# Low parts of the second- and first-layer weights made on VectorE instead of GpSimd in the first chunk

## The diff under test

Five subtractions (`w2_lo` pieces 0, 1, 2 and `w1_lo` pieces 2, 3, each 128 x 1024) go from GpSimd's stream to VectorE's. `w1_lo` piece 1 was on VectorE already, piece 0 stays on GpSimd. On ScalarE the splits `w1_split(3)` and `w2_split(1)` trade places.

```diff
 scalar, first_chunk():
                 router_score(0)
-                w1_split(3)
+                w2_split(1)
                 hidden_hi(1, 0, True)
                 nonlinear(2, 0)
                 nonlinear(3, 0)
                 scaled_hi(1, 1)
                 hidden_hi(2, 0, True)
-                w2_split(1)
+                w1_split(3)
 vector, first_chunk():
                 w1_low(1)
                 hidden(0, 0, True)
                 logits(0)
+                w2_low(0)
                 hidden(1, 0, True)
                 ranks(0)
                 hidden(2, 0, True)
+                w1_low(2)
                 gates(0, True)
                 hidden(3, 0, True)
                 scaled_lo(1, 1)
+                w2_low(1)
                 for u in range(SU, U):
                     hidden(u, 0, True)
+                    if u == SU:
+                        w1_low(3)
                     if u == MOD_AT:
                         residual(1, 1)
                         logits(1)
                     if u == MOD_AT + 2:
                         ranks(1)
+                        w2_low(2)
+            def w2_low(j):
+                dve.wait_ge(w2_hi_done[j], 1)
+                V.tensor_tensor(w2_lo[:, j], w2_sb[:, j], f32(w2_hi[:, j]), ALU.subtract).then_inc(w2_lo_done[j], 1)
 gpsimd, first_chunk():
-                w2_low(0)
-                w1_low(2)
-                low(0, 0)
-                low(1, 0)
-                w1_low(3)
-                low(2, 0)
-                w2_low(1)
-                for u in range(3, U):
+                for u in range(U):
                     low(u, 0)
-                    if u == MOD_AT:
-                        w2_low(2)
```

More of the change, by code:

```diff
@@ L771, in low @@
                                 ALU.subtract).then_inc(lo_done[r], 1)
[L773 to L779, removed]
-            def first_chunk():
-                w2_low(0)
-                w1_low(2)
-                low(0, 0)
-                low(1, 0)
-                w1_low(3)
-                low(2, 0)
-                w2_low(1)
-                for u in range(3, U):
+            def first_chunk():
+                for u in range(U):
                     low(u, 0)
-                    if u == MOD_AT:
-                        w2_low(2)
             def chunk(k, par, last=False):
```

## The computation

```python
# layer 0: modulated projection, with a residual
out = einsum('bsi,io->bso', x * ys[:, None, :], weight) * d[:, None, :]
x = x + out
# layer 1: shared expert plus the two best of eight routed experts
shared_out = (silu(x @ sw1.T) * (x @ sw3.T)) @ sw2.T
s = sigmoid(x @ router_w.T + t_bias)
_, topk_idx = top_k(s + router_bias, 2)
s_sel = take_along_axis(s, topk_idx, axis=1)
denom = sum(s_sel, axis=1)
gates = where(denom > EPS, s_sel / (denom + EPS), 0.5)
combine = sum(gates[:, :, None] * one_hot(topk_idx, 8), axis=1)
H = gelu(einsum('nd,ehd->enh', x, rw1))
O = einsum('enh,edh->end', H, rw2)
x = x + (shared_out + einsum('end,ne->nd', O, combine)) / 3
```

## The kernel as it stood

| | |
|---|---|
| time, median of 3 runs | 362.46 us (361.95 to 364.54) |
| the profiled execution's own time | 362.47 us |
| its span | 360.7 us |
| TensorE busy | 349.3 us (97%) |
| VectorE busy | 218.7 us (61%) |
| GpSimd busy | 144.9 us (40%) |
| ScalarE busy | 164.2 us (46%) |
| TensorE busy, 15 to 25 us | 10.00 of 10 us |
| TensorE busy, 25 to 30 us | 3.34 of 5 us |
| TensorE busy, 40 to 45 us | 3.12 of 5 us |
| VectorE `comb_s` (L628), router of chunk 0, then of chunk 1 | 2.35 us, then 0.19 us |
| granted TensorE clock | full in all slices |

### Profiler output for the unedited kernel

The page is one execution under the profiler, slowest core; times in us unless marked ns, Lnnn a source line. Parts: engine busy times, 40 slices in busy tenths (PEclk is TensorE's granted clock), DMA queues, the critical chain, the costliest instruction groups (busy, mean ns, idle before and its releaser), DMA issues.

```text
span 360.7 us, 4657 instructions
## 1 busy us (share of the span) xinstructions
PE 349.3 (97%) x1600; PEld 277.6 (77%) x1600; DVE 218.7 (61%) x408; ACT 164.2 (46%) x280; POOL 144.9 (40%) x108
## 2 busy tenths in 40 slices
PE   7889799999999999999999999999999999999996
PEld 6667577878887888878888788887888788888884
DVE  4899597759455692566735685545936559234223
ACT  5753565355371454524552454614546154525331
POOL 1574464124632245314551245413454135523551
PEclk9999999999999999999999999999999999999999
DMA  7700701700431005310331104310041101411001
GB/s 259 313 0 3 288 5 60 291 2 1 176 118 58 0 16 162 116 58 0 100 123 77 52 0 155 137 58 0 2 174 58 58 0 40 151 44 61 0 0 59
DMA packets 9597, 29.55 MB, mean 82 GB/s; under 512 B 1392, under 2 KB 2288, under 8 KB 9584
## 3 DMA queue, kind: packets, MB, share of 16 engines
q1 hardware_dynamic: 9008, 28.97, 21.8%
q10 hardware_dynamic: 576, 0.43, 0.4%
HBM read 25.07 MB, written 4.33 MB: 81 GB/s over the span
## 4 chain that ended last, share of the span: by engine, by line
PE 85%; DVE 9%; DMA 3%; issue 1%; ACT 1%; SPq 0%; DVEq 0%; ACTq 0%
PE first_ps L247 15%; PE first_ps L252 15%; PE first_ps L248 15%; PE out_ps L252 11%; PE out_ps L248 11%; PE out_ps L247 11%; DVE hid L655 2%; PE x_ps L247 2%; PE x_ps L248 2%; PE x_ps L252 2%; DMA comb_b<-comb_rows 1%; PE x_ps L296 1%; DMA w_sb<-in_w_dram 1%; DVE above L602 1%; DVE comb_s L628 1%
## 5 line engine op out<-in xcount | busy, mean ns | idle before, releaser
L770 POOL TENSOR_TENSOR hid_lo<-hid,hid_hi 128x512 fp32r<-128x512 f32 x95 | 129.3, 1364 | 198.1 <-ACT hid_hi L469 198.1
L247 PE MATMUL first_ps<-x_hi,w_hi 128*128 128x512 f32 x256 | 101.9, 398 | 3.3 <-DVE nonlin L643 2.2
L248 PE MATMUL first_ps<-x_hi,w_lo 128*128 128x512 f32 x256 | 100.7, 393 | 0.0
L252 PE MATMUL first_ps<-x_lo,w_hi 128*128 128x512 f32 x256 | 98.3, 394 | 0.5 <-DVE x_lo L573 0.5
L655 DVE TENSOR_TENSOR hid<-nonlin,comb_b 128x512 f32<-128x512 f32 x64 | 49.6, 785 | 73.0 <-ACT nonlin L461 58.9
L461 ACT ACTIVATE nonlin<-first_ps 128x512 f32<-128x512 f32 x64 | 38.2, 599 | 86.2 <-PE first_ps L252 86.1
L252 PE MATMUL out_ps<-hid_lo,w_hi 128*128 128x512 f32 x192 | 76.4, 398 | 0.6 <-POOL hid_lo L770 0.6
L247 PE MATMUL out_ps<-hid_hi,w_hi 128*128 128x512 f32 x192 | 75.8, 395 | 1.2 <-ACT hid_hi L469 1.2
L248 PE MATMUL out_ps<-hid_hi,w_lo 128*128 128x512 f32 x192 | 76.0, 396 | 0.0
L469 ACT ACTIVATE hid_hi<-hid 128x512 fp32r<-128x512 f32 x96 | 60.0, 625 | 23.4 <-DVE hid L655 23.4
L247 PEld LDWEIGHTS first_ps<-x_hi,w_hi 128*128 128x128 f32 x256 | 48.1, 188 | 16.8 <-issue 3.7
(11 more groups left out here) (73 smaller groups left out, 239.4 us busy)
## 6 DMA issues: line engine op xcount, KB each, us to landing
comb_b<-comb_rows SPq DMA_DIRECT2D x32, 512.0 KB, 4.0
x_sb<-in_x_dram SPq DMA_DIRECT2D x7, 512.0 KB, 5.3
out_dram<-out_sb SPq DMA_DIRECT2D x7, 512.0 KB, 2.6
w_sb<-in_w_dram SPq DMA_DIRECT2D x6, 512.0 KB, 9.9
x_sb<-in_x_dram SPq DMA_DIRECT2D x2, 256.0 KB, 3.2
w_sb<-in_w_dram SPq DMA_DIRECT2D x2, 256.0 KB, 5.5
comb_rows<-combT SPq DMA_DIRECT2D x32, 4.0 KB
w_sb<-in_w_dram ACTq DMA_DIRECT2D x2, 128.0 KB, 4.3
```

The costliest lines, as they stand in the source:

```text
L247: nc.tensor.matmul(out_ap, hi_l, hi_r, start=start, stop=False)
L248: nc.tensor.matmul(out_ap, lo_l, hi_r, start=False, stop=False)
L252: return nc.tensor.matmul(out_ap, hi_l, lo_r, start=False, stop=stop)
L770: G.tensor_tensor(hid_lo[:, r, :], hid[:, r, :], f32(hid_hi[:, r, :]), ALU.subtract).then_inc(lo_done[r], 1)
```

## On the chip

Run time went down by 0.56%.

The kernel after takes 362.35 us, the kernel before 364.24 us (medians of 20 executions each). The ratio is 0.9944, with a 95% interval of 0.9919 to 0.9969: faster by 0.56%, about 2.0 us. The ratio leaves out one slow execution of the kernel after (365.66 us), so it isn't exactly the quotient of the two medians. The profiled execution took 359.87 us, its span is 358.0 us (before 362.47 and 360.7). VectorE is busy for 218.3 us (before 218.7), GpSimd for 134.2 us (before 144.9): five subtractions of about 1.2 us came to VectorE, and its busy time did not rise.

The account below looks back on a forecast made before the run. TensorE, 97% busy, was taken as the bound, with only chunk 0 pauses to win back. A 2.9 us head start, less 2.5 us for two pieces, plus about 1.2 us, gave 1.6 us gain: 360.9 us, range 359.2 to 363.4 us.

Parts of the forecast that it names:

- 360.9 us, range 359.2 to 363.4.: Predicted time of the whole kernel after the change; within 1% of before was given 0.84, faster by over 1% 0.10.
- TensorE can only win back its pauses in chunk 0.: TensorE, 97% busy, could regain only chunk 0 pauses: 1.66, 1.18 and 0.53 us, plus some 1.5 us of smaller ones.
- About 2.5 us of new work up to the gates and 5.4 us of overlap saved, so 2.9 us.: VectorE up to chunk 0's gates: two added pieces, 2.5 us, against about 5.4 us saved; `comb_b` some 2.9 us earlier.
- Unit 4 starts 2.9 us earlier.: Unit 4 of chunk 0, for which VectorE had idled 3.26 us, was to come some 2.9 us earlier.
- The pause at 27 us stays or grows by 0.7 us, because TensorE waits for the piece behind unit 2.: TensorE's 1.66 us pause in chunk 0 stays or grows 0.7 us, needing `w1_lo` piece 2, made on VectorE behind `hidden(2)`.
- From 40.8 us on, 2.5 us for two more pieces, 1.2 us saved, so 1.6 us of gain at the last pause.: VectorE nearly full until the last pause: 2.9 us head start, less 2.5, plus about 1.2; chunk 1's `x2_lo` 1.6 us earlier.
- Slower, if the new subtractions were held up, 3 to 6 us in all.: Slower case: GpSimd's 1.3 us unit subtractions hold up VectorE's five new ones, costing 3 to 6 us; about 364 us.

## Afterwards

### Why the prediction was right, and where its terms were off

The main cause of the gain: in the router of chunk 0 VectorE's small operations were held up by GpSimd's 2.4 to 2.6 us subtractions, and the change takes those away. The sum into `above` fell from 2.51 to 0.42 us and `comb_s` from 2.35 to 0.19 us, and from VectorE's first `nonlin` to `combT`, the router's last product, the time fell from 17.18 to 13.91 us. With all five subtractions left on GpSimd and two of them merely moved behind the router, the kernel reached 0.9955 of the time before, as the whole change did (0.9944). With two useless subtractions put into GpSimd's idle time beside the router it lost 1.5% again.

From the first `nonlin` to the end of TensorE's last pause in chunk 0 the traces read 43.31 us before and 40.84 us after. The 2.47 us are 3.27 us won in the router and 1.20 us won on the way of `comb_b` through DRAM, less 2.00 us lost behind unit 4. No edit touches the middle term, and in eight kernels it took 6.8 to 8.0 us without following the edits, so it is taken as chance. What is left for the change is 1.3 us in these two traces, against 1.6 us predicted and 2.0 us by the medians (by the interval 1.1 to 3.0 us). The forecast was right in its mechanism; that the traces show 2.5 us owes half to luck.

- "360.9 us, range 359.2 to 363.4." Measured 362.35 us. The kernel before itself reads 364.24 us over 20 executions, where 362.46 us over three stood at hand: the gain was 2.0 us where 1.6 was counted, and the time lies 1.45 us over the forecast because the starting point lies 1.8 us over the one used.
- "TensorE can only win back its pauses in chunk 0." Right. TensorE is busy without a pause from 60 to 340 us in both kernels.
- "About 2.5 us of new work up to the gates and 5.4 us of overlap saved, so 2.9 us." The balance was 3.27 us (17.18 less 13.91). The mechanism was right; the composition was a little different: `tie` is still held (1.53 us), `s_sel` took the place of `gate_f` (1.28 us each).
- "Unit 4 starts 2.9 us earlier." Mis-sized: 4.64 us (40.77 to 36.13 us). Of this 0.17 us are an earlier start of the kernel's work, 3.27 us the router, and 1.20 us the way of `comb_b` through DRAM, from `combT` to unit 4: 8.00 us before, 6.80 us after.
- "The pause at 27 us stays or grows by 0.7 us, because TensorE waits for the piece behind unit 2." The wait is there, 1.28 us for that piece, but this step failed in its sign: the pause was 1.66 us. The piece came sooner than the product that TensorE had waited for. Ahead of it VectorE got 3.1 us of work more (two pieces of 1.22 us and the product of unit 2, 0.69 us), and it lost 3.4 us of hold-ups (2.09 us of `above`, 1.29 us of `lg`). The first new subtraction started at 18.24 us, 0.14 us ahead of GpSimd's first `hid_lo`, and so it was `hid_lo` that was held (2.24 us); TensorE had no pause from 14 to 25.5 us, so this cost nothing.
- "From 40.8 us on, 2.5 us for two more pieces, 1.2 us saved, so 1.6 us of gain at the last pause." From the start of unit 4 to the end of the last pause it was 18.13 us before and 20.13 us after: 2.0 us lost where 1.3 were counted. The two pieces took 3.2 us, not 2.5, as the last one took 2.12 instead of 1.23 us, held by a unit's `hid_lo`. VectorE also waited 0.79 us for the second router's `score`, where it had not waited before. About 2.3 us of hold-ups saved stand against that. With this last piece back on GpSimd the same stretch was 19.06 us.
- "Slower, if the new subtractions were held up, 3 to 6 us in all." Four of the five took 1.2 us; one was held, for 0.9 us.

The prediction didn't see that the pause at 27 us can bring down the clock. With only the first two pieces moved TensorE paused for 3.34 us, was granted the lower clock from 30 to 36 us, VectorE later waited 0.67 us longer for a product of TensorE (how much of this is the pause and how much the clock isn't shown), and the kernel took 1.0037 of the time before (0.9998 to 1.0075).

### What to carry to other kernels

When a small VectorE operation takes microseconds in a trace, look at what GpSimd is doing at that moment: the end of the one and the end of the other tell whether it was held. Here a GpSimd subtraction of 2.4 to 2.6 us cost the critical VectorE chain beside it up to 2.2 us, however idle GpSimd was, so place such an instruction beside VectorE work that reads PSUM, or beside VectorE's own idle time, before moving it to another engine. And moving work onto VectorE puts it in the order of that queue: who waits for its product now waits for all that stands ahead. Price a delay along the chain that ends last, not by the pause nearest to it: two extra subtractions made the nearest pause 2.1 us longer and the end of chunk 0 came 4.4 us later.

### What the runs showed of the hardware

- A hold-up also hits an operation with one input: the scalar addition on 128 x 4 numbers took 2.05 us beside a GpSimd subtraction, 0.17 us else. The Trainium skill, "SBUF — State Buffer", section "Who interferes with whom", counts `tensor_scalar` among the operations that can take the shared port pair in a two-port mode; the trace agrees that it can be held. The reduction into `rank` ran beside a `hid_lo` (49.05 and 49.12 us in the kernel after) and neither was held (0.42 and 1.30 us); by that section, which says that `tensor_reduce` never contends on trn2, the trace agrees.
- Behind long pauses of TensorE the granted clock falls. Behind pauses of 3.34 us (only the first two pieces moved) and 3.37 us (two extra subtractions on GpSimd), at 27 to 30 us, it was 0.50 for about 6 us; behind pauses of up to 1.66 us in chunk 0 it stayed at 1.00. What this costs depends on who sets the end: in the first kernel VectorE waited 0.67 us longer for a product of TensorE, in the second the time from unit 4 to the last pause's end was 20.13 us, as in the kernel after.
- The same happens at the start, with no edit there. In the profiled execution of the kernel after with only ScalarE's two splits back in their old order TensorE paused 1.81 us for its first inputs and was then granted 0.50 from about 8 to 18 us. Its first nonlin came at 19.68 us instead of 15.42 us, and the span is 362.6 us, 4.6 us over that of the kernel after, while from the first nonlin to the end of chunk 0's last pause the two took nearly the same (41.12 and 40.84 us). With all five subtractions on GpSimd, two of them later, that first pause was 2.08 us and the clock fell too; where it was 1.48 us or less it didn't. Windows of the first of these; columns: stretch, length, busy time of TensorE, its weight load, VectorE, ScalarE and GpSimd, granted clock, DMA share, GB/s:

```profile
6.00:8.00 2.00, 1.27 (x5) 1.03 (x6) 1.62 (x4) 1.62 (x5) 0.00 (x0) 0.93 1.07 403
...
16.00:18.00 2.00, 2.00 (x6) 1.54 (x6) 1.53 (x3) 1.34 (x2) 0.00 (x0) 0.51 0.04 14
18.00:20.00 2.00, 2.00 (x23) 1.30 (x22) 0.32 (x1) 0.95 (x2) 0.00 (x0) 1.00 0.00 0
```

Such a start is one part of the spread between single times, which is larger than the gain itself: of the nine executions of that kernel the two with a mean granted clock of 0.986 took 364.4 us and five with 1.00 took 360.4 to 361.5 us. It isn't the whole of it, as a sixth with 1.00 took 366.2 us. The traces are compared by a stretch behind the start for that reason.
